# A new order of the four engines' work in a six-layer attention and FFN stack, with the FFN's centring done by a matrix

## The chip, the cores and the metric

One core of a Trainium2 chip. The metric is device time in microseconds of one execution. Three runs of the kernel before gave a median of 3175.08 us (3173.4 to 3178.28).

## What is computed

The input is 128 samples of 32 tokens of width 128. A first stage (a mixture of five experts chosen by a label and two shared ones) gives the x of a stack of six layers; its result is added to the input. Only the stack is touched by the change. One layer is:

```
x = attn(shift(x)) + x     # qkv = x @ Wqkv (128 -> 3072); q, k: l2 norm per head, scale, rotary
                           # 16 heads of 64; causal softmax over the 32 tokens of a sample; @ Wo
x = ffn(shift(x)) + x      # mu = mean(x); var = mean((x-mu)^2); xn = (x-mu)/sqrt(var+1e-5)*g + b
                           # a, gate = xn @ W1 + b1 (128 -> 682); (a * gelu(gate)) @ W2 + b2
```

## The kernel before, in words

**Tiles and turns.** x lies transposed, width on the 128 partitions. A tile is 128 tokens (four samples), a group is four tiles (512 tokens), and there are 8 groups and so 32 tiles in a layer. The four engines run the same program of turns: a turn is one group, its tiles are j = 0 to 3. In the step of tile n, different stages work on different tiles: the projection to q, k, v on tile n; norms on n-1; transposes of q and k and the scores on n-2 (QK_LAG); the softmax's last part on n-3 (P_LAG); the product with v and the output projection on n-4 (AT_LAG). The FFN runs in the same turn on the group of two turns ago: its mean and variance in j=0, the first half of its up projection in j=2, the second half and the down projection in j=3. Three turns are unrolled, then a loop (`Fori` with `hint_back_edge=True`, the announced branch) does the rest up to turn 47, and two last turns are unrolled. Each engine's order within a tile is written out by hand in its function `turn`; nothing else orders the work than semaphores.

**PE** (`turn`, L838) does in a tile: `project` c=0 (three matmuls of 512 columns, L713 to L715), `transpose_qk` f=0 (four matmuls, L725), `project` 1, `attend` half 0 (64 small matmuls on quarter tiles, L770), `transpose_qk` 1, `attend` half 1, `project` 2, in j=0 `mean_x` (L797), `transpose_qk` 2, `project` 4 and 5, `transpose_qk` 3, `project` 3, then the mask (L738) and 128 small matmuls of `score` (L747), and `project_out` (L786). c = 0, 1 are q, 2, 3 are k, 4, 5 are v. In j=2 the three up matmul groups (L819 to L823) stand ahead of the score, in j=3 the other three behind it; `mean_square` (L805) is in j=0, `ffn_down` (L834) ends the turn.

**PSUM** is handed out by two rings, whose order of keys is the order in which PE fills the banks: the a ring (four banks; qkv, attend, up, down; L141) and the x ring (two banks; transposes, mean, variance, output projection; L154). `Ring.bank` gives a key its bank by its place in the list, so a group of matmuls waits (`a_free`, `x_free`) until the reader of the group that had the bank before is done. `project` 2 and 4 take the banks of `project` 0 and 1.

**ACT** (`turn`, L991) squares q and k out of PSUM (L903), copies v (L908) and the transposed q and k (L918) and the attention's output (L958, halves by bank pair) out of PSUM, makes the split of the next tile (L921), logarithms and exponentials of the norms, the softmax's exponential (L975, last in the tile), the FFN's square, logarithm, deviation and GELU.

**DVE** (`turn`, L1240) multiplies q and k by the rotary tables: `rotary` c, two instructions (L1167), which wait for the square of the same c and for `transpose_qk` c to have read the buffer, and free the a bank. It sums the squares (L1174), takes the softmax's maximum away (L1190, L1192), sums its exponentials (L1198, L1200), transposes p (L1154), adds the attention's output to x (L1209), subtracts the FFN's mean (`centre`, L1218), and does the gate (L1228) and the last addition (L1238).

**POOL** (`turn`, L1114) refines the norms (L1070 to L1076), divides p (L1110), multiplies q and k by their norms (L1105), adds the rotary halves (L1097), splits x (L1062), and does two FFN steps (L1080, L1084).

**At the end of a layer** (j=3 of its last turn) ACT and DVE split the next layer's Wqkv into two parts, six pieces each (L226, L232); the next turn's `project` waits for them piece by piece.

## Time and profile of the kernel before

| | us or share |
|---|---|
| median of 3 runs | 3175.08 |
| the profiled execution | 3170.64 |
| its span, first to last instruction | 3168.5 |
| PE busy | 2987.8 (94%) |
| DVE busy | 2569.2 (81%) |
| POOL busy | 2340.4 (74%) |
| ACT busy | 2011.9 (63%) |
| mean granted TensorE clock | 0.985 |

The six layers begin at about 400 us. Busy time is the sum of the instructions' own durations with overlaps taken out. The ends of matmuls are modelled, so on PE the step from one start to the next tells more than a duration.

### The profile page before, as it was taken

The page shows a single profiled execution, that of the slowest core. Times are in us where ns is not written, and L with a number is a line of the kernel's source. Part 1 is how long each engine was busy: PE and PEld are TensorE (multiplying, and loading weights), DVE is VectorE, ACT ScalarE, POOL GpSimd, SP SyncE. Part 2 cuts the span into 40 slices and gives each one's busy share as a digit, 9 for nine tenths or more (in the row PEclk, how much of TensorE's full clock was granted, in tenths as well). Part 3 has the DMA queues.
Part 4 walks back from the last instruction along what each step waited for, and adds up shares of the span by engine and source line. Part 5 has one row for each costly group of instructions (what it writes and reads, how often), then busy time and mean ns, then how long its engine had stood idle before and what let it go on. Part 6 is the DMA issues. An engine that isn't in the chain of part 4 may idle for free. (4 is left out here: it accounts for less than half of the span.)

```text
span 3168.5 us, 149079 instructions
## 1 busy us (share of the span) xinstructions
PE 2987.8 (94%) x61920; PEld 2328.1 (73%) x61920; DVE 2569.2 (81%) x4192; ACT 2011.9 (63%) x3915; POOL 2340.4 (74%) x2485
## 2 busy tenths in 40 slices
PE   8999799999999999999999999999999999999995
PEld 6777577777777776777777777777777777777774
DVE  6666688888888888888888888888888888888883
ACT  4444467666676676666766766666667676676663
POOL 2222498888787887887877878887788887788881
PEclk9999899999999999999999999999999999999997
DMA  3000000000000000000000000000000000000000
GB/s 118 0 0 0 20 8 3 3 3 3 10 30 3 3 3 3 10 29 3 3 3 3 10 30 3 3 3 3 24 16 3 3 3 10 5 3 3 3 3 28
DMA packets 9143, 33.23 MB, mean 10 GB/s; under 512 B 1310, under 2 KB 3100, under 8 KB 7708
## 3 DMA queue, kind: packets, MB, share of 16 engines
q1 hardware_dynamic: 8172, 24.23, 2.2%
q8 instruction: 528, 8.65, 1.1%
q10 hardware_dynamic: 432, 0.26, 0.0%
q14 instruction: 11, 0.09, 0.0%
HBM read 22.39 MB, written 2.10 MB: 8 GB/s over the span
## 5 line engine op out<-in xcount | busy, mean ns | idle before, releaser
L1097 POOL TENSOR_TENSOR rcos<-rcos,rsin 128x512 f32<-128x512 f32 x768 | 967.2, 1283 | 6.2 <-DVE rsin L1167 6.0
L1105 POOL TENSOR_TENSOR rcos<-rcos,rn 128x1024 f32<-128x1024 f32 x384 | 732.2, 1907 | 0.2
L1167 DVE TENSOR_TENSOR rcos<-psum,tab 128x512 f32<-128x512 f32 x768 | 530.8, 691 | 220.0 <-ACT sq L903 110.1
L903 ACT ACTIVATE sq<-psum 128x512 f32<-128x512 f32 x768 | 459.1, 598 | 326.4 <-PE psum L715 305.3
L713 PE MATMUL psum<-wqkv_hi,xs_hi 128*128 128x512 f32 x1152 | 544.0, 472 | 27.9 <-DVE wqkv_lo L232 9.0
L1167 DVE TENSOR_TENSOR rsin<-psum,tab 128x512 f32<-128x512 f32 x768 | 522.9, 681 | 0.0
L725 PE MATMUL psum<-ident_sb,rcos 128*128 128x128 f32 x3072 | 474.5, 277 | 0.8 <-DVE x L1209 0.7
L1174 DVE TENSOR_REDUCE ss<-sq 128x16 f32<-128x1024 f32 x384 | 464.2, 1209 | 0.0
L715 PE MATMUL psum<-wqkv_hi,xs_lo 128*128 128x512 f32 x1152 | 459.7, 399 | 0.0
L714 PE MATMUL psum<-wqkv_lo,xs_hi 128*128 128x512 f32 x1152 | 457.1, 397 | 0.0
L725 PEld LDWEIGHTS psum<-ident_sb,rcos 128*128 128x128 f32 x3072 | 370.5, 141 | 109.4 <-issue 29.7
L786 PE MATMUL psum<-oT,wout_sb 128*128 128x128 f32 x3072 | 395.7, 280 | 51.4 <-issue 49.2
L786 PEld LDWEIGHTS psum<-oT,wout_sb 128*128 128x128 f32 x3072 | 365.7, 192 | 68.8 <-issue 59.0
L770 PEld LDWEIGHTS psum<-pT,v_sb 32*64 32x64 f32 x24576 | 289.9, 132 | 131.7 <-issue 131.5
L770 PE MATMUL psum<-pT,v_sb 32*64 32x32 f32 x24576 | 332.6, 225 | 27.2 <-DVE x L1238 23.3
L975 ACT ACTIVATE p_sb<-s_sb 128x512 f32<-128x512 f32 x192 | 121.3, 632 | 329.4 <-DVE s_sb L1192 328.9
L1110 POOL TENSOR_TENSOR p_sb<-p_sb,rinv 128x512 f32<-128x512 f32 x192 | 202.1, 1053 | 171.5 <-DVE rinv L1200 170.8
L918 ACT COPY kT<-psum 128x512 f32<-128x512 f32 x384 | 228.1, 594 | 144.0 <-PE psum L725 144.0
L713 PEld LDWEIGHTS psum<-wqkv_hi,xs_hi 128*128 128x128 f32 x1152 | 220.1, 191 | 79.8 <-issue 55.2
L958 ACT COPY oT<-psum 128x512 f32<-128x512 f32 x384 | 224.3, 585 | 56.0 <-PE psum L770 56.0
L747 PEld LDWEIGHTS psum<-kT,qT 64*32 64x32 f32 x24576 | 226.1, 105 | 44.6 <-issue 44.3
L715 PEld LDWEIGHTS psum<-wqkv_hi,xs_lo 128*128 128x128 f32 x1152 | 218.8, 190 | 51.0
(118 smaller groups left out, 5094.3 us busy)
## 6 DMA issues: line engine op xcount, KB each, us to landing
wqkv_sb<-wqkv_dram SPq DMA_DIRECT2D x6, 1536.0 KB, 6.3
wout_sb<-wout_dram SPq DMA_DIRECT2D x6, 512.0 KB, 3.6
out_dram<-xin SPq DMA_DIRECT2D x8, 256.0 KB, 2.0
w_sb<-w_dram SPq DMA_DIRECT2D x6, 341.0 KB, 6.5
xin<-xT_in_dram SPq DMA_DIRECT2D x1, 1792.0 KB, 11.4
w_raw<-wi_dram SPq DMA_DIRECT2D x5, 256.0 KB, 2.7
w_raw<-wo_dram SPq DMA_DIRECT2D x5, 256.0 KB, 3.0
w_sb<-w_dram SPq DMA_DIRECT2D x6, 128.0 KB
```

The costliest lines, as they stand in the source:

```text
L713: nc.tensor.matmul(psum[:, b, :], xs_hi[:, j % 2, :], wqkv_hi[:, w], start=True, stop=False)
L714: nc.tensor.matmul(psum[:, b, :], xs_hi[:, j % 2, :], wqkv_lo[:, w], start=False, stop=False)
L715: nc.tensor.matmul(psum[:, b, :], xs_lo[:, j % 2, :], wqkv_hi[:, w], start=False, stop=True).then_inc(a_full[b], 1)
L725: last = nc.tensor.transpose(psum[:, X0 + b, i * P:(i + 1) * P], rcos[:, j % 2, f, i * P:(i + 1) * P], ident_sb[:, :])
L770: last = nc.tensor.matmul(psum[64 * odd:64 * odd + 64, (S0, S0 + 1, a0, a0 + 1)[b], SEQ * hp:SEQ * (hp + 1)], v_sb[t, j, hh * HD:(hh + 1) ...
L786: last = nc.tensor.matmul(psum[:, X0 + b, 0:TILE], wout_sb[:, hp, :], oT[:, hp, :], start=hp == 0, stop=hp == HP - 1)
L903: nc.scalar.activation(sq[:, c, :], psum[:, b, :], ACT.Square).then_inc(sq_done, 1)
L918: nc.scalar.copy((qT, kT)[f // 2][:, pairs, :], src).then_inc(x_free[b], 1)
L1097: last = nc.gpsimd.tensor_tensor(c[:, :, own], c[:, :, own], s[:, :, other], ALU.add)
L1105: nc.gpsimd.tensor_tensor(t, t, rn[:, (j - 1) % 2, HEADS * qk:HEADS * (qk + 1)].unsqueeze(2).to_broadcast([P, HEADS, HD]), ALU.mult).then_ ...
L1167: last = nc.vector.tensor_tensor(dst.rearrange("p (h e) -> p h e", e=HD), src, tab[:, t:t + 1, :].to_broadcast([P, 8, HD]), ALU.mult)
L1174: nc.vector.tensor_reduce(ss[:, j % 2, HEADS * qk:HEADS * (qk + 1), 0], sq[:, 2 * qk:2 * qk + 2, :].rearrange("p c (h e) -> p (c h) e", e= ...
```

## The change

The PE order becomes `project` 0, 1; `transpose_qk` 1, 0; `attend` 0, 1; `transpose_qk` 2; in j=0 `mean_x`; `transpose_qk` 3; `project` 2, 4, 3; in j=2 the up projection's first half; `project` 5; score; in j=0 `mean_square`; then as before. The rings' keys follow. The FFN's centring becomes a matrix: centre_w is the identity less mean_w, so the matmul of L797 gives x less its mean, and a copy on ACT takes it to xc; DVE's `centre` goes. ACT does the softmax's exponential at the head of the next tile's step, DVE sums the exponentials one tile earlier and at the end of its step, POOL divides at the end of its step; DVE sums the squares of k ahead of the softmax and adds the attention's output ahead of `guard_sums`. No instruction but `centre` changes its engine or its count.

```diff
 def a_ring_keys():
     keys = []
     for j in range(GT):
-        keys += [("qkv", j, 0), ("qkv", j, 1), ("att", j, 0), ("att", j, 1), ("qkv", j, 2), ("qkv", j, 4), ("qkv", j, 5), ("qkv", j, 3)]
+        keys += [("qkv", j, 0), ("qkv", j, 1), ("att", j, 0), ("att", j, 1), ("qkv", j, 2), ("qkv", j, 4), ("qkv", j, 3)]
         if j == 2:
             keys += [("up", j, c) for c in range(3)]
+        keys += [("qkv", j, 5)]
         if j == 3:
             keys += [("up", j, c) for c in range(3, 6)]
         if j == 3:
@@ -154,10 +155,10 @@
 def x_ring_keys():
     keys = []
     for j in range(GT):
-        keys += [("qkT", j, 0), ("qkT", j, 1)]
+        keys += [("qkT", j, 1), ("qkT", j, 0), ("qkT", j, 2)]
         if j == 0:
             keys += [("mean", j, 0)]
-        keys += [("qkT", j, 2), ("qkT", j, 3)]
+        keys += [("qkT", j, 3)]
...
+        centre_w = sbuf(root, "centre_w", [P, P])
...
+                                prepared(nc.vector.tensor_tensor(centre_w[:, :], ident_sb[:, :], mean_w[:, :], ALU.subtract))
...
-                    if c == 5 and runs(it, j, AT_LAG):
+                    if c == 3 and runs(it, j, AT_LAG):
...
-                    nc.tensor.matmul(psum[:, X0 + b, :], mean_w[:, :], group_of(it)[:, :, 0:SEQ], start=True,
+                    nc.tensor.matmul(psum[:, X0 + b, :], centre_w[:, :], group_of(it)[:, :, 0:SEQ], start=True,
...
                     for j in range(GT):
                         if runs(it, j, 0):
                             project(it, j, 0)
+                            project(it, j, 1)
                         if runs(it, j, QK_LAG):
+                            transpose_qk(it, j, 1)
                             transpose_qk(it, j, 0)
-                        if runs(it, j, 0):
-                            project(it, j, 1)
                         if runs(it, j, AT_LAG):
                             attend(it, j, 0)
+                            attend(it, j, 1)
                         if runs(it, j, QK_LAG):
-                            transpose_qk(it, j, 1)
-                        if runs(it, j, AT_LAG):
-                            attend(it, j, 1)
-                        if runs(it, j, 0):
-                            project(it, j, 2)
+                            transpose_qk(it, j, 2)
                         if j == 0 and has_ffn(it):
                             mean_x(it)
                         if runs(it, j, QK_LAG):
-                            transpose_qk(it, j, 2)
-                        if runs(it, j, 0):
-                            project(it, j, 4)
-                            project(it, j, 5)
-                        if runs(it, j, QK_LAG):
                             transpose_qk(it, j, 3)
                         if runs(it, j, 0):
+                            project(it, j, 2)
+                            project(it, j, 4)
                             project(it, j, 3)
                         if j == 2 and has_ffn(it):
                             ffn_up(it, j, 0)
+                        if runs(it, j, 0):
+                            project(it, j, 5)
+                        if runs(it, j, QK_LAG):
+                            score(it, j)
                         if j == 0 and has_ffn(it):
                             mean_square(it)
-                        if runs(it, j, QK_LAG):
-                            score(it, j)
                         if j == 3 and has_ffn(it):
                             ffn_up(it, j, 1)
...
-                    if f == 0:
+                    if f == 1:
...
-                    m = it * GT + j - QK_LAG
...
+                    m = it * GT + j - P_LAG
...
+                def centre(it):
+                    key = ("mean", 0, 0)
+                    b = x_ring.bank(key)
+                    act.wait_ge(x_full[b], x_ring.nth(key, it))
+                    nc.scalar.copy(xc[:, :], psum[:, X0 + b, :]).then_inc(x_free[b], 1)
...
                     for j in range(GT):
+                        if j == 1 and has_ffn(it):
+                            deviation(it)
+                        if j == 2 and has_ffn(it):
+                            normalized_high(it)
+                        if j == 1 and has_ffn(it):
+                            take_parameters(it)
+                        if runs(it, j, P_LAG):
+                            exponentials(it, j)
                         if runs(it, j, 0):
                             square(it, j, 0)
-                            next_shift(it, j)
                         if runs(it, j, 1):
                             norm_logs(it, j)
-                        if j == 2 and has_ffn(it):
-                            normalized_high(it)
+                        if runs(it, j, QK_LAG):
+                            take_qkT(it, j, 1)
                         if runs(it, j, 0):
                             square(it, j, 1)
                         if runs(it, j, QK_LAG):
                             take_qkT(it, j, 0)
                         if runs(it, j, 1):
                             guess_norms(it, j)
-                        if runs(it, j, QK_LAG):
-                            take_qkT(it, j, 1)
-                        if j == 0 and has_ffn(it):
-                            take_parameters(it)
                         if runs(it, j, AT_LAG):
                             take_oT(it, j, 1)
+                        if runs(it, j, QK_LAG):
+                            take_qkT(it, j, 2)
+                        if runs(it, j, AT_LAG):
+                            take_oT(it, j, 0)
+                        if j == 0 and has_ffn(it):
+                            centre(it)
+                            square_centred(it)
                         if runs(it, j, 0):
                             square(it, j, 2)
-                        if runs(it, j, AT_LAG):
-                            take_oT(it, j, 0)
-                        if runs(it, j, QK_LAG):
-                            take_qkT(it, j, 2)
-                        if j == 0 and has_ffn(it):
-                            square_centred(it)
+                            next_shift(it, j)
                         if runs(it, j, QK_LAG):
                             take_qkT(it, j, 3)
                         if runs(it, j, 0):
                             square(it, j, 3)
-                            values(it, j, 4)
-                        if j == 0 and has_ffn(it):
-                            log_variance(it)
                         if j == 1 and has_ffn(it):
                             normalized(it)
                         if runs(it, j, 0):
-                            values(it, j, 5)
-                        if j == 0 and has_ffn(it):
-                            deviation(it)
+                            values(it, j, 4)
                         if j == 2 and has_ffn(it):
                             gelus(it, j)
+                        if j == 0 and has_ffn(it):
+                            log_variance(it)
+                        if runs(it, j, 0):
+                            values(it, j, 5)
...
-                                        b = a_ring.bank(("qkv", 3, 3))
-                                        act.wait_ge(a_full[b], a_ring.nth(("qkv", 3, 3), it))
+                                        b = a_ring.bank(("qkv", 3, 5))
+                                        act.wait_ge(a_full[b], a_ring.nth(("qkv", 3, 5), it))
...
-                        if runs(it, j, QK_LAG):
-                            exponentials(it, j)
...
-                    pool.wait_ge(rinv_done, known(it * GT + j - P_LAG + 1))
+                    pool.wait_ge(rinv_done, known(it * GT + j - QK_LAG + 1))
...
                     for j in range(GT):
+                        if j == 1 and has_ffn(it):
+                            divide_deviation(it)
                         if j == 2 and has_ffn(it):
                             normalized_low(it)
-                        if j == 1 and has_ffn(it):
-                            divide_deviation(it)
                         if runs(it, j, 1):
                             refine_norms(it, j)
-                        if runs(it, j, P_LAG):
-                            divide_sums(it, j)
+                        if runs(it, j, 0):
+                            swapped_add(it, j, 0)
+                            shift_lo((j + 1) % 2, it * GT + j + 1)
                         if runs(it, j, 1):
+                            multiply_norms(it, j, 1)
                             multiply_norms(it, j, 0)
                         if runs(it, j, 0):
-                            shift_lo((j + 1) % 2, it * GT + j + 1)
-                            swapped_add(it, j, 0)
-                        if runs(it, j, 1):
-                            multiply_norms(it, j, 1)
-                        if runs(it, j, 0):
                             swapped_add(it, j, 1)
+                        if runs(it, j, QK_LAG):
+                            divide_sums(it, j)
...
-                    m = it * GT + j - P_LAG
+                    m = it * GT + j - QK_LAG
...
-                def centre(it):
-
-                    for key in (("wo", 2, 0), ("wo", 3, 0)):
-                        dve.wait_ge(x_free[x_ring.bank(key)], x_ring.nth(key, it - 1))
-                    b = x_ring.bank(("mean", 0, 0))
-                    dve.wait_ge(x_full[b], x_ring.nth(("mean", 0, 0), it))
-                    nc.vector.tensor_tensor(samples(xc[:, :]), group_of(it)[:, :, 0:SEQ],
-                                            samples(psum[:, X0 + b, :]), ALU.subtract).then_inc(x_free[b], 1)
...
                         if runs(it, j, 0):
                             rotary(it, j, 0)
                             rotary(it, j, 1)
-                        if runs(it, j, P_LAG):
-                            sum_exp(it, j)
-                        if j == 0 and has_ffn(it):
-                            centre(it)
-                        if runs(it, j, 0):
+                            sum_squares(j, 0)
                             rotary(it, j, 2)
-                            sum_squares(j, 0)
                             rotary(it, j, 3)
+                            sum_squares(j, 1)
                         if runs(it, j, P_LAG):
                             transpose_p(it, j)
                         if j == 3 and has_ffn(it):
                             gate(it, j)
                         if runs(it, j, QK_LAG):
                             subtract_max(it, j)
+                        if runs(it, j, AT_LAG):
+                            add_attention(it, j)
                         if runs(it, j, 0):
-                            sum_squares(j, 1)
                             guard_sums(it, j)
...
-                        if runs(it, j, AT_LAG):
-                            add_attention(it, j)
+                        if runs(it, j, QK_LAG):
+                            sum_exp(it, j)
                         if j == 3 and has_ffn(it):
                             add_ffn(it, j)
```

## Rows read from the trace of the kernel before

**Rows 1.** Busy time by stretch: tile j=1, then its whole turn; busy (instructions) by engine, clock.
```profile
1499.80:1511.50 11.70, 10.51 (x303) 8.57 (x302) 10.36 (x18) 8.35 (x17) 10.85 (x13) 1.00 0.01 3
...
1491.10:1547.50 56.40, 54.41 (x1261) 42.73 (x1260) 48.04 (x78) 38.23 (x76) 46.87 (x50) 1.00 0.01 3
```

**Rows 2.** The matmul of L797, once (two instructions) in each of 48 turns.
```profile
L797 PE MATMUL psum<-x,mean_w x96: 590/592/1222, 455.7 to 3133.5; 128*128 x90, 128*128 128x512 f32 x6
```

**Rows 3.** Timeline of PE in tile j=1: start us, us, engine, line, operation, tiles, count.
```profile
1499.88 0.48 PE L713 MATMUL psum<-wqkv_hi,xs_hi 128*128 128x512 f32 x1
...
1500.75 0.86 PE L770 MATMUL psum<-pT,v_sb 32*64 32x32 f32 x64
1501.54 0.66 PE L725 MATMUL psum<-ident_sb,rcos 128*128 128x128 f32 x4
1502.13 0.86 PE L770 MATMUL psum<-pT,v_sb 32*64 32x32 f32 x64
1502.91 0.50 PE L713 MATMUL psum<-wqkv_hi,xs_hi 128*128 128x512 f32 x1
...
1503.71 0.60 PE L725 MATMUL psum<-ident_sb,rcos 128*128 128x128 f32 x4
1504.07 0.48 PE L713 MATMUL psum<-wqkv_hi,xs_hi 128*128 128x512 f32 x1
...
1504.85 0.39 PE L713 MATMUL psum<-wqkv_hi,xs_hi 128*128 128x512 f32 x1
...
1505.55 0.60 PE L725 MATMUL psum<-ident_sb,rcos 128*128 128x128 f32 x4
1505.91 0.48 PE L713 MATMUL psum<-wqkv_hi,xs_hi 128*128 128x512 f32 x1
...
1506.83 0.39 PE L738 MATMUL psum<-mask_bf,ident_bf 128*128 128x256 bf16 x2
1507.15 1.29 PE L747 MATMUL psum<-kT,qT 64*32 64x32 f32 x128
...
1510.62 1.16 PE L786 MATMUL psum<-oT,wout_sb 128*128 128x128 f32 x9 [1.20 <-issue]
```

**Rows 4.** Timeline of PE in tile j=2, the first half of the FFN's up projection.
```profile
1519.47 0.40 PE L819 MATMUL psum<-xn_hi,w_hi 128*128 128x512 f32 x1
...
1520.80 0.50 PE L819 MATMUL psum<-xn_hi,w_hi 128*128 128x512 f32 x1 [0.46 <-ACT v_sb L908]
...
1521.60 0.39 PE L819 MATMUL psum<-xn_hi,w_hi 128*85 128x512 f32 x1
...
1522.29 0.39 PE L738 MATMUL psum<-mask_bf,ident_bf 128*128 128x256 bf16 x2
```

**Rows 5.** Who waited for whom: us in total, times, longest us.
```profile
PE psum L770 <- DVE x L1238: 23.3, 21, 3.0
...
PE psum L713 <- DVE wqkv_lo L232: 9.0, 5, 1.8
```

**Rows 6.** Timeline of DVE in tile j=1.
```profile
1499.90 0.59 DVE L1209 TENSOR_TENSOR x<-psum,x 64x128 f32 x2
...
1502.32 0.69 DVE L1167 TENSOR_TENSOR rcos<-psum,tab 128x512 f32<-128x512 f32 x1 [0.50 <-PE psum L725]
1502.93 0.68 DVE L1167 TENSOR_TENSOR rsin<-psum,tab 128x512 f32<-128x512 f32 x1
1503.53 0.68 DVE L1198 TENSOR_REDUCE sums<-p_sb 128x16 f32<-128x512 f32 x1
1504.24 0.25 DVE L1200 RECIPROCAL rinv<-sums 128x16 f32<-128x16 f32 x1
```

**Rows 7.** Timeline of ACT in tile j=1.
```profile
1503.10 0.59 ACT L958 COPY oT<-psum 128x512 f32<-128x512 f32 x1 [0.28 <-PE psum L770]
```

**Rows 8.** Groups of instructions from 1500 to 2000 us: busy us, mean ns, then idle before.
```profile
L1218 DVE TENSOR_TENSOR xc<-x,psum 128x512 f32<-128x512 f32 x8 | 5.5, 688 | 5.5 <-PE psum L797 5.5
```

**Rows 9.** DMA queues: packets, MB, share of 16 engines.
```profile
q8 instruction: 528, 8.65, 1.1%
```

## Prediction

> **What bounds the kernel now.** I read the engines' busy time by stretch first. In a turn of the steady loop, 56.40 us long, PE is busy 54.41, DVE 48.04, POOL 46.87 and ACT 38.23 [rows 1]: PE has almost no idle time and every other engine has 8 us or more. The matmul of L797 comes once in a turn, 48 times from 455.7 to 3133.5 [rows 2], so a turn is 2677.8 / 47 = 57.0 us on average, and 48 of them make most of the 3168.5. A microsecond of a turn is worth 48 of the total.
>
> Since busy time on PE hides small gaps, I then read PE's own timeline of tile j=1 and took the steps from one start to the next [rows 3]. P is a `project`, T a `transpose_qk`, A a half of `attend`. A P takes 0.78 behind a T (1504.07 to 1504.85) but 0.70 behind another P (1504.85 to 1505.55). A T between two P takes 0.36 (1503.71 to 1504.07), between two A 0.59. An A takes 0.79 and 0.78. The P ahead of an A takes 0.87, 0.09 more than the 0.78 usual behind a T: turning from full to quarter tiles costs something, and before it happens twice a tile. The P ahead of the mask takes 0.92, 0.14 over 0.78; in j=2, where up matmuls stand between, the mask follows 0.69 after the last group [rows 4], so the 0.14 is a wait of the score, for ACT's copy of the T that stood just ahead.
>
> What is left in waits: in j=2 the second up group starts 1.33 after the first, not 0.70, since the bank is late from ACT's copy of v [rows 4]; `attend` in j=0 waits for the FFN's last addition on DVE, 21 times, 23.3 us, and the first project of a layer 5 times for the weights' split, 9.0 us [rows 5]; and `project_out` in j=1 stands 1.20 us with no releaser [rows 3].
>
> **The change on PE, by position.** Before, P0 T P A T A P T P P T P is 0.78 + 0.36 + 0.87 + 0.79 + 0.59 + 0.78 + 0.80 + 0.36 + 0.78 + 0.70 + 0.36 + 0.92 = 8.09 us up to the mask. After, it is P P T T A A T T P P P P. For it:
> - P0 0.78, P1 0.70.
> - T1 behind a P with a T behind: four matmuls whose starts, by the 0.36 of a T between P, are 0.11 apart: 0.44.
> - T0 with an A behind is not in the trace: between 0.44 and the 0.59 of a T with A on both sides. Most of that surplus is ahead of the A, as with the P; I take 0.53. T2, with an A ahead only: same ends, 0.49. T3 0.36.
> - A A without a T between: at most 0.79 + 0.78 = 1.57; at least 1.29, what the score's 128 small matmuls take [rows 3]. The nearest row is attend's own; I take 1.50.
> - P2 0.78, then three P at 0.70; the last one ahead of the mask has no wait, as T3 lies 3 us back.
>
> Sum 7.68, so 0.41 less in j=1 and j=3. In j=0 the variance matmul and in j=2 the up projection already stood between the last P and the mask, so the 0.14 was not paid there: 0.27 less each. Mask, score, `project_out` and down stay. The mean's matmul has the same shape with another matrix: nothing.
>
> In j=2 the up groups were 1.33 + 0.80 + 0.69 = 2.82. After, the second one's bank comes from `rotary` 2 and no longer from a copy of v that stands behind all squares. Counted by DVE's order (below) that rotary ends some 0.25 us after it is due, and the group behind a wait takes 0.10 more: 3 x 0.70 + 0.35 = 2.45, 0.37 less. Ends: the 0.63 wait stays, or none is left.
>
> Per turn: 0.41 + 0.41 + 0.27 + 0.27 + 0.37 = 1.73 us, times 48 = 83 us.
>
> **The change beside it.** `attend` in j=0 now starts P P T T = 2.45 us into the tile, not P T P = 2.01, and DVE reaches the FFN's addition 0.2 us sooner (1.21 us of the sum of squares of k moves ahead of the gate, `sum_exp`, 0.68 + 0.25 [rows 6], moves in). The 5 long waits of `attend` are those of layer changes (up to 3.0, so 15 of the 23.3 us); the 16 others average 0.5 and go: 8 us. At a layer change DVE starts its split 0.6 us sooner (1.21 out, the attention's addition, 0.59 [rows 6], in): with `sum_exp` behind it, I count 0.7 a change, 4 us.
>
> **What I cost at nothing, and its cover.** `centre` leaves DVE (0.69 a turn [rows 8]) and is a copy on ACT, 0.59 by its neighbour [rows 7]; ACT is idle 18 us of a turn, and only j=0's `square` 2 comes 0.4 later. If ACT had no room, each late square would hold `rotary` and so the bank of a project. The exponential, the sum and the division move from engine queue to engine queue without new work. Behind DVE's wait for the exponential stands `rotary` 0 of the next tile, and behind POOL's for the sum `divide_deviation` and `refine_norms`. POOL has 9.5 us of a turn free; its product for q now comes last of the two, ends about 12 us into a tile, and T1 wants it 12.5 us in at the earliest: covered, by 0.5 us in a bare tile and 1.5 or more in all four, each of which has an extra on PE. No queue of SP or DMA is moved.
>
> **The tightest place** is DVE behind T0. `rotary` 0 must wait until T0 has read the buffer; DVE started 0.78 after the first matmul of the T behind an A (1501.54 [rows 3], 1502.32 [rows 6]); I take 0.72 behind a T, so 1.92 + 0.72 = 2.64 us; four instructions, 0.61 from start to start, end at 5.1. P4 takes the bank of `project` 1; its matmul is due at 5.58 and its weights, for which I allow 0.3, before that. It holds by some 0.2 us, if DVE is free at 2.64. Its last steps before are: attention's addition, after `project_out`'s end 0.3 into the tile, 0.6, the guard 0.3, `sum_exp` 0.95: 2.15. It holds by 0.5.
>
> **Sum.** 83 + 8 + 4 = 95 us off the profiled execution's 3170.6: 3075.6. The median of three runs is 4.4 above that execution, so 3080.
>
> **The rivals.**
> - *The rotaries come late.* If DVE's round, its 10.36 us of work in a tile [rows 1] and about 1 us of waits for T0, the squares and the exponential, is longer than PE's tile, P4 waits for `rotary` 1. A bare PE tile is now 11.0, the extras bring the mean to 13.7, which speaks against it; for it speaks that both rotaries hang on one T. At 0.3 us a tile, 192 tiles: 58 us back, 3138.
> - *Instructions come too late.* The 1.20 us stop of `project_out` in j=1 has no releaser and comes right behind the score, whose 128 loads and 128 matmuls take 1.29 us. The instruction queue moved 8.65 MB in 528 packets, 16.4 KB each, 11 a turn; at 1.1% of 16 engines a packet took 1.06 us [rows 9]. I read the stop as a wait for one. Two halves of `attend` in a row are such a run too, 256 instructions in 1.50 us. If one of the four in a turn falls on a block's edges as that score does, it stops 1.20 - (1.50 - 1.29) = 1.0 us, 48 us: 3128. Against it: the count of PE's instructions ahead of each score stays, so the edges stay, and the ones that now fall into attends leave over 3 us of other work in the block.
> - *Slower.* It is the softmax chain: DVE takes the maximum away, ACT does the exponential, now ahead of the next `square` 0, DVE sums and only then comes to `rotary` 0. If squares 2 and 3 are late on ACT behind two output copies, DVE reaches the maximum late and the chain closes over the tile. DVE's work in a turn is 48.04 - 0.69 = 47.4; with more than (56.4 - 47.4) / 4 = 2.3 us of waits a tile it is slower than before. At 2.7 us a turn is 58.2: 86 us more, 3261. I count 1 to 1.5 us of waits, so it is unlikely.
> - *PE is not bound by these steps.* If the surpluses of 0.09 and 0.23 come from the sequencer's work on semaphores, which stays, only the waits go: 0.28 in two tiles, 0.37 in one, 8 + 4 us in all: about 43 us, 3132.
>
> One rule on the pages speaks to the second rival. The Trainium skill (Runtime: NRT & Kernel Launch, Instruction fetch mechanics) says that instructions come in blocks of 256, the next one being loaded while the current one runs, and that this is hidden because dispatch is slower than the filling. By it the sum would stay at 3080 and the second rival would be void; the stop in `project_out` [rows 3] disagrees, if it is a fetch.
>
> **Chances.** Forecast 0.62. Late rotaries 0.13, late instructions 0.08, the sequencer's work 0.07, slower 0.07; 0.03 that the gains and losses cancel. Every case but the last two is faster by over 0.2% (6 us, about what a measurement of this kernel can tell from no change): 0.90; within 0.2%: 0.03; slower: 0.07. The range: the open steps T0, T2 and A A give up to 0.35 us a tile less and 0.2 more than I took. All at the low end would be 67 us, but DVE's 0.2 us at P4 stops the gain there: 38 us, 3042, and I go to 3040. Upward it takes in the three faster rivals: 3140.
>
> **What would show it.** In the profile after: PE's start-to-start steps as listed, above all A A near 1.50 and the mask 0.70 behind the last P; a turn (L797 to L797) near 55.3 on average; no or short waits of `attend` for the FFN's addition outside layer changes; the 1.2 us stop still in `project_out` of j=1. A `project` that waits for rsin in most tiles would mean the first rival, an issue stop inside `attend` the second, DVE idle for the exponential while PE waits the third.

## Result and profile after

The median is 3133.6 us (four runs, 3126.0 to 3140.9), against 3174.2 (3171.8 to 3178.3) for the kernel before on the same chip: ratio 0.9876, 95% interval 0.986 to 0.9892. The forecast was 3080 us with a range of 3040 to 3140: faster, as said, and in the range, but by 41 us and not by 94.

First the matmul that comes once a turn (L797 before, L800 after), which gives the mean turn:

```profile
L800 PE MATMUL psum<-x,centre_w x96: 590/692/1216, 460.8 to 3102.4; 128*128 x90, 128*128 128x512 f32 x6
```

2641.6 / 47 = 56.2 us a turn, against 57.0 [rows 2]. The forecast had 55.0 for this mean (57.0 less 1.98). So the loss is inside the turns. A turn of the kernel after by engine; the columns here and in [rows 1] are PE, PE's loads of weights, DVE, ACT and POOL, then PE's granted clock, the DMA share and GB/s:

```profile
2437.28:2492.67 55.39, 53.10 (x1261) 42.62 (x1260) 46.99 (x78) 38.07 (x76) 46.98 (x50) 1.00 0.01 3
```

PE is still the bound, and the others still have 8 us of room. PE's timeline in tile j=1 of that turn, to be laid beside [rows 3]:

```profile
2450.47 0.48 PE L716 MATMUL psum<-wqkv_hi,xs_hi 128*128 128x512 f32 x1
...
2451.25 0.40 PE L716 MATMUL psum<-wqkv_hi,xs_hi 128*128 128x512 f32 x1
...
2451.94 1.03 PE L728 MATMUL psum<-ident_sb,rcos 128*128 128x128 f32 x8
2452.91 1.49 PE L773 MATMUL psum<-pT,v_sb 32*64 32x32 f32 x128
2454.33 1.09 PE L728 MATMUL psum<-ident_sb,rcos 128*128 128x128 f32 x8
2455.18 0.48 PE L716 MATMUL psum<-wqkv_hi,xs_hi 128*128 128x512 f32 x1
...
2458.02 0.39 PE L741 MATMUL psum<-mask_bf,ident_bf 128*128 128x256 bf16 x2
2458.34 1.29 PE L750 MATMUL psum<-kT,qT 64*32 64x32 f32 x128
2459.56 1.05 PE L789 MATMUL psum<-oT,wout_sb 128*128 128x128 f32 x7
2461.36 1.16 PE L789 MATMUL psum<-oT,wout_sb 128*128 128x128 f32 x9 [0.75 <-issue]
```

From start to start: two parts of project 0.78 and 0.69; two transposes 0.97 (forecast 0.44 + 0.53 = 0.97); both attend halves 1.42 (1.50); two transposes 0.85 (0.85); four parts of project 2.84 (2.88). From the first project to the mask 7.55 us, where the forecast had 7.68 and the kernel before 8.09. These steps came as said or better. The same attend one tile on, in j=2:

```profile
2463.75 1.03 PE L728 MATMUL psum<-ident_sb,rcos 128*128 128x128 f32 x8
2464.72 1.22 PE L773 MATMUL psum<-pT,v_sb 32*64 32x32 f32 x102
2467.35 0.44 PE L773 MATMUL psum<-pT,v_sb 32*64 32x32 f32 x26 [1.41 <-issue]
2467.72 1.09 PE L728 MATMUL psum<-ident_sb,rcos 128*128 128x128 f32 x8
...
2470.74 0.39 PE L822 MATMUL psum<-xn_hi,w_hi 128*128 128x512 f32 x1
...
2473.01 0.39 PE L716 MATMUL psum<-wqkv_hi,xs_hi 128*128 128x512 f32 x1
```

It takes 3.00 us, not 1.42: after 102 matmuls PE stands, and nothing in the profile released it, which the profile calls "issue". It does so in each of the loop's 44 turns, by 1.58 us in the median. PE's list of waits, columns as in [rows 5]:

```profile
PE psum L773 <- issue: 68.2, 51, 2.6
PE psum L789 <- issue: 25.5, 46, 0.9
PE psum L773 <- DVE x L1235: 16.4, 6, 3.0
...
PE psum L716 <- issue: 10.4, 32, 0.7
...
PE psum L716 <- DVE wqkv_lo L234: 4.2, 5, 0.9
```

The first line is the larger part of the loss. The second is the old stop of `project_out` in j=1, smaller than its 1.20 of before [rows 3]. The fourth is new: in 31 of the 44 turns PE also stands at the loop's first matmul, 0.28 us in the median. The waits of attend for the FFN's addition went from 21 to the 6 at the start and at layer changes, and those for the split weights from 9.0 to 4.2 us [rows 5], as forecast.

In some turns the stop has a second price. The turn at 2547.75, from the same attend on, first the timeline, then the stretches by engine:

```profile
2577.55 0.44 PE L773 MATMUL psum<-pT,v_sb 32*64 32x32 f32 x26 [1.41 <-issue]
2577.92 1.25 PE L728 MATMUL psum<-ident_sb,rcos 128*128 128x128 f32 x8
2578.82 0.78 PE L716 MATMUL psum<-wqkv_hi,xs_hi 128*128 128x512 f32 x1
...
2580.25 0.63 PE L716 MATMUL psum<-wqkv_hi,xs_hi 128*128 128x512 f32 x1
...
2582.51 0.39 PE L822 MATMUL psum<-xn_hi,w_hi 128*128 128x512 f32 x1
```

```profile
2548.00:2577.00 29.00, 27.47 (x736) 22.79 (x737) 24.98 (x42) 20.98 (x45) 24.36 (x27) 1.00 0.01 3
2579.00:2581.90 2.90, 2.90 (x8) 2.28 (x8) 0.79 (x2) 1.98 (x5) 2.90 (x4) 0.50 0.02 6
2583.00:2600.00 17.00, 17.00 (x458) 13.75 (x457) 14.42 (x23) 15.52 (x29) 13.24 (x14) 1.00 0.01 3
```

The granted clock is 1.00 (2.4 GHz) up to the stop, 0.50 (1.2 GHz) all through the 2.9 us of the second stretch, and 1.00 again; a part of project takes 1.43 there (2578.82 to 2580.25), not 0.78. From the transposes behind attend to the up projection it is 4.59 us (2577.92 to 2582.51), where the turn above has 3.02 (2467.72 to 2470.74): 1.57 more. By the start times that is so in 18 of the loop's 44 turns, some 1.6 us each.

That the stop is a late block of instructions can be seen in the DMA view of 2463.5 to 2467.5, 40 slices of 0.1 us. The queue of instructions moved the only packet, 16 KB:

```profile
DMA  0000000000080000000000000000000000000000
...
DMA packets 1, 0.02 MB, mean 4 GB/s; under 512 B 0, under 2 KB 0, under 8 KB 0
```

The packet starts in the twelfth slice, at 2464.65, takes 1.29 us, and PE goes on 1.41 us behind its end. In this trace 82 of the 88 stops of over 0.45 us that come later than 500 us end 1.2 to 1.6 us behind such a packet, in that of before 45 of 47; in the other kernels it is from half of them to all. The Trainium skill (Runtime: NRT & Kernel Launch, Instruction fetch mechanics) says that instructions come in blocks of 16 KiB, 256 instructions, and that their loading is hidden by slow dispatch. The size agrees (8.65 MB in 528 packets [rows 9]); the hiding doesn't: 128 matmuls with 128 loads of weights pass here in 1.42 us and PE then waits.

### The profile page after: what moved, and what is told of

Same layout as the page of the kernel before. It is cut to its first block and busy times, and to the rows that moved or that the text cites. A ratio compares the mean times of both kernels' runs of the same rounds, so it can differ in the third digit from the quotient of the medians.

```text
span 3139.1 us, 149122 instructions
## 1 busy us (share of the span) xinstructions
PE 2943.7 (94%) x61920; PEld 2354.2 (75%) x61920; DVE 2514.0 (80%) x4145; ACT 2005.1 (64%) x3963; POOL 2344.3 (75%) x2485
## 3 DMA queue, kind: packets, MB, share of 16 engines
q8 instruction: 528, 8.65, 1.1%
## 5 line engine op out<-in xcount | busy, mean ns | idle before, releaser
L1112 POOL TENSOR_TENSOR rcos<-rcos,rn 128x1024 f32<-128x1024 f32 x384 | 723.5, 1906 | 0.1
L716 PE MATMUL psum<-wqkv_hi,xs_hi 128*128 128x512 f32 x1152 | 503.7, 437 | 31.7 <-issue 10.4
L728 PE MATMUL psum<-ident_sb,rcos 128*128 128x128 f32 x3072 | 430.9, 282 | 6.2 <-POOL rcos L1112 3.0
L728 PEld LDWEIGHTS psum<-ident_sb,rcos 128*128 128x128 f32 x3072 | 355.9, 144 | 71.9 <-ACT kT L917 22.5
L773 PE MATMUL psum<-pT,v_sb 32*64 32x32 f32 x24576 | 296.2, 225 | 84.6 <-issue 68.2
L773 PEld LDWEIGHTS psum<-pT,v_sb 32*64 32x64 f32 x24576 | 269.3, 131 | 122.7 <-issue 122.4
L917 ACT COPY qT<-psum 128x512 f32<-128x512 f32 x384 | 226.2, 589 | 81.7 <-PE psum L728 81.4
```

What stands on the lines that cost most here:

```text
L716: nc.tensor.matmul(psum[:, b, :], xs_hi[:, j % 2, :], wqkv_hi[:, w], start=True, stop=False)
L728: last = nc.tensor.transpose(psum[:, X0 + b, i * P:(i + 1) * P], rcos[:, j % 2, f, i * P:(i + 1) * P], ident_sb[:, :])
L773: last = nc.tensor.matmul(psum[64 * odd:64 * odd + 64, (S0, S0 + 1, a0, a0 + 1)[b], SEQ * hp:SEQ * (hp + 1)], v_sb[t, j, hh * HD:(hh + 1) ...
L1112: nc.gpsimd.tensor_tensor(t, t, rn[:, (j - 1) % 2, HEADS * qk:HEADS * (qk + 1)].unsqueeze(2).to_broadcast([P, HEADS, HD]), ALU.mult).then_ ...
```

## Experiments

**Theory F**: PE stops where a block of 256 instructions ends and the next one is late. The ends of the blocks are called edges below. Its rivals: the stop belongs to attend (a wait, or 256 short instructions in a row), or to the order. To move the edges, PE gets instructions that do nothing, here called pads: waits on a semaphore long since fulfilled. Two in a row are merged into one instruction. Ratios are to the kernel before on the same chip.

**The matrix alone**, in the kernel before: centre_w in L797 and the copy on ACT in place of `centre` on DVE.

```diff
-nc.tensor.matmul(psum[:, X0 + b, :], mean_w[:, :], group_of(it)[:, :, 0:SEQ], start=True,
+nc.tensor.matmul(psum[:, X0 + b, :], centre_w[:, :], group_of(it)[:, :, 0:SEQ], start=True,
...
+                    nc.scalar.copy(xc[:, :], psum[:, X0 + b, :]).then_inc(x_free[b], 1)
```

> The kernel before with only the centring changed: matmul with the identity less the mean's matrix, copy on ACT ahead of the FFN's square, nothing on DVE. The prediction's step (nothing on the path): 3174 within 6 us. Rival: DVE's 0.7 us a turn was on the path at the head of j=0, where attend waits for the FFN's last addition: up to 20 us faster.

3169.5 us, ratio 1.001 (0.9995 to 1.0026). It shows no gain by itself, so what was gained is put down to the order.

**Instructions added inside the turn.** The pad is in j=0 and j=1, and in the three turns that are written out ahead of the loop as well, so every block edge moves.

```diff
+                            if j in (0, 1):
+                                for _ in range(32):
+                                    pe.wait_ge(zeroed, 1)
                             project(it, j, 3)
```

> The kernel after with 32 waits that are already fulfilled in PE's order of j=0 and 32 in j=1 (16 instructions each), so that the edges between the blocks of 256 instructions lie 32 instructions earlier for j=2. Theory F (the stop inside attend of j=2, 1.3 to 1.6 us a turn, is a late block of instructions, because the sequencer stood at the wait of transpose_qk 0 for the bank of project_out and so asked for the block late; the clock falls to 1.2 GHz behind it in a third of the turns): the stop goes or moves, the slow stretches behind it go, the total is 50 to 95 us below the kernel after, near 3060. Rival A (256 small matmuls in a row stop for a reason of their own, in the array or in PSUM): the stop stays in attend of j=2 at the same matmul, total as after or 5 to 15 us above for the added instructions, 3134 to 3150.

3228.8 us, ratio 1.0205 (1.0176 to 1.0234). A miss in the time. The attend of j=2 has no stop (1.42 us), nor has `project_out` of j=1; but others came: in the attends of j=1 and j=3 and at the end of j=2's score.

```profile
PE psum L773 <- issue: 103.7, 92, 3.3
PE psum L789 <- issue: 75.3, 46, 2.0
```

I had counted the 32 instructions of a turn and not the 96 ahead of it. The stop isn't attend's of j=2, then; it moved to other places.

**Each half behind its own transpose**: T0, A0, T1, A1, T2, with x_ring and ACT's copies in that order.

```diff
-                            transpose_qk(it, j, 1)
                             transpose_qk(it, j, 0)
                         if runs(it, j, AT_LAG):
                             attend(it, j, 0)
+                        if runs(it, j, QK_LAG):
+                            transpose_qk(it, j, 1)
+                        if runs(it, j, AT_LAG):
                             attend(it, j, 1)
```

> The kernel after with transpose_qk 0 ahead of attend's first half and transpose_qk 1 between the halves (rings and ACT's two copies follow), all else as after. Theory F: the only wait for the bank of project_out now comes behind attend's first half, the block is asked for in time, no stop in attend; the turn of full to quarter tiles twice a tile costs 0.2 to 0.3 us a tile, 40 to 55 us, the stop and the slow clock give 90 back: total 3080 to 3105. Rival A (256 in a row stop by themselves): also no stop, the same number; this run does not part it from F. Rival B (the stop has no part, the missing gain is in waits for rotary and squares): total 3170 or more, since the switch cost comes back and nothing goes.

3118.0 us, ratio 0.9842 (0.9812 to 0.9871); a little short of what was expected. The edges stay. In j=2 the stop is 0.44 us in the median instead of 1.58:

```profile
PE psum L789 <- issue: 20.8, 45, 0.8
...
PE psum L773 <- issue: 17.0, 37, 1.6
```

51 us of stops at attend went (68.2 - 17.0), of which about 11 show in the time (0.9876 - 0.9842, times 3167), and the two intervals overlap. The halves apart cost 0.59 + 2 x 0.79 where in a row they take 1.42, and the transposes around them get back only a part of that. The half clock behind this attend came in 3 turns of the loop, not 18.

**A wait put early in the kernel before.** In the trace of after PE's queue stands at the second transpose's wait for `project_out`'s bank until about 26.1 us into the turn and asks for the block at 27.4. So I gave attend's first half of the kernel before the same wait.

```diff
                     if half == 0:
+                        if runs(it, j, QK_LAG):
+                            key = ("qkT", j, 1)
+                            pe.wait_ge(x_free[x_ring.bank(key)], x_ring.nth(key, it) - 1)
                         pe.wait_ge(pT_done, m + 1)
```

> The kernel before with one wait more: attend's first half waits for the bank of project_out that transpose_qk 1 behind it waits for anyway, so the sequencer stands there until the attention's addition on DVE is done. Theory F: the block of instructions that starts in project_out of j=1 is asked for some 2 us later, and attend's second half in j=2 stops about 0.8 us (0.4 to 1.2) without a releaser, as it never did: 20 to 60 us on the total, more if the clock falls behind it, 3195 to 3240. Rival A or B: the wait costs at most the 0.1 to 0.2 us that attend starts later, 0 to 20 us, and no stop comes inside attend.

3191.2 us, ratio 1.0085 (1.0059 to 1.0111), and no stop in the attend of j=2. Inconclusive: in j=2 the wait stands in the trace on attend's first load of weights and not ahead of it, so the queue may have run on; and a turn has two instructions more. Where its 25 us went was not followed up.

**The edges moved, the turns unchanged.** The next three have pads ahead of everything, where PE waits for its first data: 15 instructions in the kernel after, 84 in the kernel before and in the split order.

```diff
-                    pe.wait_ge(small_loaded, 48)
+                    for _ in range(32):
+                        pe.wait_ge(small_loaded, 48)
```

> The kernel after, with 15 more PE instructions (waits on a semaphore long since fulfilled) issued once ahead of the loop, where PE is idle; nothing inside the turns changes, so every edge of the 256-instruction blocks falls 15 instructions earlier in a turn. Theory F (PE stops where the next block of its instructions lands late, and where that happens hangs on the position of the edges): the stop of 1.58 us in the attend of the third tile (j=2) falls under 0.3 us, and another grows, in the score or the project_out of the second tile (j=1) or of the last (j=3), by about 0.8 us each; time 3105 us, between 3080 and 3140, ratio to the kernel before about 0.98. Rival W (the attend of j=2 stops for a wait on DVE or ACT, or because 256 short matmuls stand in a row): nothing moves, the attend of j=2 still shows 2.7 to 3.0 us, time 3128 to 3138, ratio 0.987.

3165.0 us, ratio 0.9985 (0.9967 to 1.0002). The attend of j=2 keeps its stop, and the score of j=3 got a new one (L774 is attend, L751 the score):

```profile
PE psum L774 <- issue: 70.0, 51, 2.4
PE psum L751 <- issue: 33.9, 45, 1.3
```

> The kernel before, with 84 more PE instructions (fulfilled waits) issued once ahead of the loop, none inside a turn. Theory F: the kernel before too pays for late blocks (1.25 us once a turn at the project_out of j=1, and 0.3 to 0.5 us elsewhere); with the edges 84 instructions earlier no run of 128 short matmuls meets an edge near its start or its end, and 60 to 75 us go: 3095 to 3110 us, ratio about 0.977, the idle time that the waits show as issue ahead of L786 falls from 49 us to under 15. Rival W: the stops belong to the steps at which they stand, the time stays at 3160 to 3170, ratio 1.00 within 0.003.

3299.5 us, ratio 1.0406 (1.0382 to 1.0429).

> The kernel of e2_split (after, but each attend half directly behind its own transpose: T0, A0, T1, A1, T2) with the 84 fulfilled waits ahead of the loop. Theory F: the remaining stops of e2_split (0.8 us at the project_out of j=1, about 0.6 us in 16 of the turns in the attend of j=2) go as well: 3055 us, between 3035 and 3085, ratio about 0.965. Rival W: equal to e2_split, 3118, ratio 0.984.

3178.8 us, ratio 1.0026 (1.0014 to 1.0038). All three missed: the stops did move with the edges, but to places that I had held harmless. Waits of the kernel before with 84 more, and its score of j=1 in one turn:

```profile
PE psum L748 <- issue: 106.0, 93, 2.5
PE psum L771 <- issue: 32.9, 74, 2.1
```

```profile
1137.92 1.01 PE L748 MATMUL psum<-kT,qT 64*32 64x32 f32 x94
1140.12 0.46 PE L748 MATMUL psum<-kT,qT 64*32 64x32 f32 x34 [1.19 <-issue]
```

The score, which never stopped inside before, now does. Counting PE's instructions from a turn's head gives the places. This table is worked out from the start times, first for runs so far, then for three that follow. A stop is the step between the two matmuls around it, in the median of the turns where it is over 0.45 us:

```
kernel, added ahead     stops at instruction (of 256), median us
before, 0               1275 (251) 1.25, 2555 (251) 0.56
after, 0                1275 (251) 0.77, 1531 (251) 1.58
e1, 96 and 16 + 16      932 (164) 1.53, 1956 (164) 1.83, 2212 (164) 1.07
e5 (after), 15          1263 (239) 0.80, 1519 (239) 1.63, 2543 (239) 0.98
e6 (before), 84         948 (180) 0.67, 1204 (180) 1.38, 2228 (180) 0.65, 2484 (180) 1.07
f2 (after), 250         1279 (255) 0.63, 1535 (255) 1.62
f3 (before), 250        1279 (255) 1.04, 2559 (255) 0.81, and the turn's first matmul
g2 (after), 222         29, 285 (29) 2.36, 1565 (29) 1.95
```

Within a kernel all fall on one place of 256, and that place moves with what is added ahead: by 12, 87, 71 places for 15, 96, 84 instructions, as the count from a turn's head can be off by a dozen (the sequencer's own instructions are taken in their order of time). With the packets above, that settles F's first half. The turns are the same instructions in e5 as in after, and it lost 1.1%, about 35 us by the ratios, as much as the new stop in the score.

**Order T0, both halves, T1.** The halves stay in a row, but the wait for `project_out`'s bank now stands behind them.

```diff
-                            transpose_qk(it, j, 1)
                             transpose_qk(it, j, 0)
                         if runs(it, j, AT_LAG):
                             attend(it, j, 0)
                             attend(it, j, 1)
                         if runs(it, j, QK_LAG):
+                            transpose_qk(it, j, 1)
                             transpose_qk(it, j, 2)
```

> After, with the order T0, both attend halves, T1, T2, T3: the halves stay in a row (256 matmuls), edges stay within 2 instructions, but the transpose ahead of them takes a PSUM bank that is free, and the one that waits for project_out's bank stands behind attend. Theory H (the block is late because PE's instruction queue stands at the transpose's wait for project_out's bank, so the request for the next block goes out about 2 us late): the stop in the attend of j=2 falls from 1.58 to under 0.4 us, 50 to 60 us less, partly given back by 0.2 us per tile where the fifth part of project now waits for the second rotary: 3085 to 3110 us, ratio 0.976. Rival R (256 short matmuls in a row outrun the next block by themselves, whatever stands ahead): the stop in the attend of j=2 stays at 1.3 to 1.9 us, time 3130 to 3150, ratio 0.987 to 0.993.

3200.8 us, ratio 1.0116 (1.0089 to 1.0143). Neither theory: the stop fell from 1.58 to 1.13 us in the median. The held queue makes at most about 0.45 of it, since this order also takes a transpose out of the block's beginning; and two new waits eat more than that:

```profile
PE psum L773 <- issue: 43.3, 52, 2.6
PE psum L728 <- ACT qT L917: 39.0, 140, 0.8
...
PE psum L800 <- ACT qT L917: 21.7, 41, 0.5
```

**A rule for the sizes.** Over eight of these traces the start of an instruction packet was fitted by a rule: PE has begun about 50 instructions of the block that it is in, plus 0.5 us. The fit is rough: in the trace of after the middle half of the packets has 49 to 124. With 1.0 us of transfer and 1.35 to PE's going on, PE stops where the other 200 instructions of a block take less than about 2.9 us. After's stop is of this kind: the block begins in `project_out`, goes through two projects and two transposes, and then come 204 of attend's 256 short instructions. I tested the rule ahead of the measurement with 250 instructions ahead of the loop, spread over the first turn.

```diff
+                        if isinstance(it, int) and it == 0:
+                            for _ in range(125):
+                                pe.wait_ge(zeroed, 1)
```

> The kernel of e2_split with 250 more PE instructions (fulfilled waits) spread over the first turn ahead of the loop, where PE waits for its inputs; the turns of the loop are unchanged. Rule R, read from the eight traces so far: the transfer of the next block of 256 instructions starts when PE has begun about 50 of the block it is in, plus 0.5 us; it takes 1.0 us and PE goes on 1.35 us after it; so PE stops where the other 200 instructions of a block take less than about 2.9 us. With edges that fall 212 to 237 instructions earlier the rule leaves one stop in the loop's body, of at most 1.2 us in the attend of j=2, and none at the project_out of j=1 (0.9 us in e2_split) or at the end of the turn (0.3 us): 3085 us, between 3075 and 3115, ratio 0.974; up to 10 us of it can be lost ahead of the loop. Rival X (no rule: the stops only move about with any added instruction, as in e5 to e7): three to four stops a turn as before, 3118 to 3180, ratio 0.984 to 1.003.

3149.1 us, ratio 0.9946 (0.9929 to 0.9962).

> The kernel after with the same 250 instructions ahead of the loop. Rule R: the stops at the project_out of j=1 (0.8 us) and at the end of the turn (0.3 us) go; the attend of j=2, 256 short matmuls behind a block's slow beginning, keeps its stop of 1.6 to 1.9 us; a second one may come in the attend of j=0 if the first block of a turn is asked for as late as the others: 3100 us without it (3085 to 3125), 3170 with it. The difference to f1_split_k250 is the price of the halves in a row: 0.8 to 1.0 us a turn for each such attend. Rival X: as f1, no order in it.

3148.0 us, ratio 0.9942 (0.9925 to 0.9959).

> The kernel before with the same 250 instructions ahead of the loop. Rule R: the stop of 1.36 us at the project_out of j=1 and that of 0.57 us at the second tile up of j=3 go, one of at most 1.2 us comes in the attend of j=2: 3120 us, between 3100 and 3145, ratio 0.984. Rival X: 3160 to 3300, ratio 1.00 to 1.04 as in e6_before_k85.

3215.9 us, ratio 1.0148 (1.0131 to 1.0165). All missed, and no test of the rule: I had reckoned the shift from e5 to e7 as 0.85 places for each instruction. In truth 250 moved the edges by 4, which is 250 of 256 up to the sequencer's own instructions. The stops of f2 stand at 1279 and 1535, as if nothing had been added; the loop of f2 begins 17 us later, which is most of the 21 us that its ratio is above after's. The kernel before did worse with the same 250, since it now also stands at the first matmul in 38 of the loop's 44 turns, 0.71 us in the median, where without them it has 1.5 us in all. These stops are most of this line of f3:

```profile
PE psum L713 <- issue: 34.1, 41, 3.0
```

So I asked again with 222, placed ahead of the projects of the first two turns, expected at 251 + 34 = 285, that is 29.

> e2_split with 222 fulfilled waits, five or four ahead of each part of project in the first two turns, which are written out ahead of the loop. In f1 to f3 250 such instructions moved the stops by 4 places and not by 250 less: the edges lie every 256 instructions, so 222 should move them 28 to 34 places later in the turn. Rule R (the next block is asked for when PE is about 50 instructions into the one before, plus 0.5 us; 1.0 us of transfer, 1.35 us until PE goes on): the stop at the project_out of j=1 (0.9 us) falls under 0.3 us, that at the end of the turn goes, the one in the attend of j=2 stays at 0.5 to 1.2 us, now at index 1560 to 1570. Turn 0.6 to 1.0 us shorter: 3085 us, between 3065 and 3115, ratio 0.974; up to 10 us can be lost ahead of the loop. Rival X (no rule for the sizes): 3118 to 3150.

3366.2 us, ratio 1.062 (1.0601 to 1.064).

> The kernel after with the same 222 waits. Rule R: the stops at the project_out of j=1 (0.8 us) and at the end of the turn (0.3 us) go; that in the attend of j=2 stays at 1.5 to 1.9 us at index 1560 to 1570: 3095 us, between 3080 and 3125, ratio 0.978; 80 us more if the attend of j=0 gets one of the same size. Rival X: 3130 to 3165.

3394.1 us, ratio 1.0712 (1.0694 to 1.073).

> The kernel before with the same 222 waits. Rule R: the stop of 1.36 us at the project_out of j=1 falls under 0.3 us, that of 0.57 us at the second tile up of j=3 goes, the attend of j=2 may get one of up to 0.8 us: 3105 us, between 3085 and 3145, ratio 0.981. The difference to g2 is then what the new order is worth where its own stop in attend stays. Rival X: 3160 to 3220.

3340.1 us, ratio 1.0558 (1.0526 to 1.0589). All three are 235 to 300 us above what was expected. In the later part of a turn the rule came out nearly: `project_out` of j=1 has no stop, and the attend of j=2 has one at 1565, of 1.95 us in the median of g2, where the expectation had 1.5 to 1.9, and of 1.09 in g1, where it had 0.5 to 1.2. But each turn of the loop is longer, by 4 us in g3 and by 6 in g1 and g2. The head of a turn of g2, and its queue of instructions:

```profile
1133.28 0.49 PE L719 MATMUL psum<-wqkv_hi,xs_hi 128*128 128x512 f32 x1 [0.92 <-issue]
...
1136.06 0.60 PE L731 MATMUL psum<-ident_sb,rcos 128*128 128x128 f32 x4 [0.69 <-issue]
1136.59 1.44 PE L776 MATMUL psum<-pT,v_sb 32*64 32x32 f32 x122
1139.90 0.43 PE L776 MATMUL psum<-pT,v_sb 32*64 32x32 f32 x6 [1.87 <-issue]
1140.26 1.11 PE L731 MATMUL psum<-ident_sb,rcos 128*128 128x128 f32 x4
1141.17 1.91 PE L803 MATMUL psum<-x,centre_w 128*128 x2
```

```profile
q8 instruction: 572, 9.37, 1.1%
```

572 packets, not 528: 44 more, one for each turn of the loop. A turn has 2619 instructions, 10 blocks and 59 instructions, so with an edge in its first 59 places it touches 12 blocks and not 11. The jump back lands 29 instructions ahead of an edge. PE stops at the turn's first matmul (0.92 us in these rows), at the edge 29 instructions in (0.69) and behind the first whole block (1.87), and a fourth time in j=2. The mean granted clock fell from 0.975 to 0.940. The Trainium skill (Runtime: NRT & Kernel Launch, Instruction fetch mechanics) says that a taken branch to a block that isn't loaded stops execution; by these rows it is a matter of where the loop begins. The same announced branch costs 1.5 us in all at the loop's head in the kernel before and 10 in after, but in g2 nearly all of these 42.1:

```profile
PE psum L719 <- issue: 42.1, 43, 1.5
```

The number of blocks alone does not decide it, since f3 has 528 packets and stops at the head too. My rule had nothing on the loop's head.

## Why the prediction went wrong

The sum promised 95 us and 41 came. That the time lies in the range is no merit of the sum: the range reached up to 3140 to take in the rivals, and what happened is the second rival, given 0.08, with another size and another price beside it.

- **The steps of PE.** Right, and better than said: 7.55 us up to the mask for 7.68. The three up groups took 2.27 (2470.74 to 2473.01) for 2.45: the wait for the bank is gone, not 0.25 us long. By the medians of the start times the tiles lost 0.48, 0.52, 0.33 and 0.52 us from j=0 to j=3 and the up groups 0.52: 2.37 us a turn, 114 us in 48 turns, where I had 83.
- **The waits beside it.** The 8 + 4 us came (23.3 to 16.4 and 9.0 to 4.2). DVE, ACT and POOL are not in PE's way; nothing of the first or third rival is there, and the fourth's surpluses went.
- **What failed** is "I take 1.50" for A A with no stop in it, and behind it the argument against the second rival, which I gave 0.08. I had it as one attend of four, at 1.0 us; it is 1.58 in the median, and 1.48 in the mean (2.90 less 1.42). The argument had two halves. That the edges stay is true: 1275 in both kernels, and 1531 is the next one (a turn has 2618 instructions before and 2619 after, one of the sequencer's more). That 3 us of other work in the block cover the load is false: PE works for 4.6 us between the two stops (2461.36 to 2465.94) and stands all the same. That work is long matmuls at the block's head, and the packet, at 27.4 us into a turn, starts only behind most of them, while the short ones come last. The wait for `project_out`'s bank delays it by a part, at most 0.45 us by e8.
- **What I didn't have at all** is the half clock behind the stop: 18 of the loop's 44 turns, 1.57 us each, so 0.64 us a turn in the mean.
- **The sum.** In the two traces a turn of the loop takes 57.36 and 56.51 us in the mean: 0.85 less. The steps gave 2.37 and the two kinds of waits 0.2; `project_out` of j=1 gave 0.4, the score and `project_out` of j=0 0.3, the up projection of j=3 0.1; down lost 0.2, mean and variance 0.2. Less the stop, 1.48, and the clock, 0.64, that is 0.85. The loop of after begins 7 us later, so the profiled executions differ by 30 us (3170.6 and 3140.9). The medians differ by 41, as the profiled execution of after is the slowest of its four.
- **By how much the order is worth.** With the edges as they are 41 us; with 250 instructions more ahead 68 us (3215.9 to 3148.0); with 222 it is 54 us slower (3340.1 to 3394.1). Of the 68, some 24 are the loop's head, where the kernel before then stands 28 us and the kernel after 4. The change of 1.2% is thus partly a matter of code that isn't in the change.

Not settled: the rule is a fit, and its 50 instructions were not varied by themselves; why PE stops at the loop's head in some kernels and not in others; why the clock falls behind one stop and not behind the next of the same length (behind 18 of 44 in the attend of j=2 of after; in e1 behind 12 of 44 stops of 1.50 us in the attend of j=1, and behind one of 44 of 1.84 us ahead of `project_out`); and whether some place of the edges lets both orders run without stops, as none tried did. No version is shown to be faster than the kernel after: the split order's 0.9842 (0.9812 to 0.9871) overlaps its 0.9876 (0.986 to 0.9892).

## What to carry to other kernels

Where PE runs hundreds of small matmuls, look for "issue" inside one line's run, count the instruction queue's packets per turn, and mark every 256th instruction: a block with long work at its head and short work behind can stop at its end. Price a new order with these edges, and don't trust a comparison of two orders at one place of them; adding a few idle instructions ahead of the loop shows how much of a gain is the order's. Two things follow that these runs only suggest: let short and long work alternate within a block, and have a loop's body touch as few blocks as it can.

## What was unexpected in the hardware

- 15 idle instructions, executed once, took the kernel after from a ratio of 0.9876 to 0.9985; 222 took it to 1.0712, with the same 48 turns of work.
- A stop of 1.4 us can cost 1.6 more, since the granted clock is 0.50 for at least 2.9 us behind it.
- A late block costs about 2.5 us from the packet's start to PE's next matmul (2.51 in the median of after), of which the transfer, 1.0 us, is less than half.
